# A fused attention, experts and transformer kernel: the second attention's keys and values, its memory, its top-k and three gathers rearranged

## The chip, the cores and the metric

The kernel runs on one core of one Trainium2 chip. The metric is the device time of one execution in microseconds (us), the median over runs. Engines are named as the profile names them: PE (matrix products), PEld (its weight loads), DVE (VectorE), ACT (ScalarE), POOL (GpSimd), SP (which issues DMAs).

## The reference

`x` is 2 x 1024 tokens of 256 channels, all float32. Cut to what matters, the program is:

```python
x = x + g0 * cross_attention(layernorm(x), ctx)      # 16 heads of 16, 154 keys per batch
x = x + g1 * moe(layernorm(x))                       # 64 experts, 8 per token, plus a shared one
# second attention: only the 204 queries with the highest mean cosine count
q_norm = q / jnp.linalg.norm(q, axis=-1, keepdims=True)
k_norm = k / jnp.linalg.norm(k, axis=-1, keepdims=True)
mean_scores = jnp.einsum('bhqd,bhkd->bhqk', q_norm, k_norm).mean(axis=-1)
_, top_idx = jax.lax.top_k(mean_scores, u)           # u = 1024 // 5 = 204, for each batch and head
attn = softmax(einsum('bhud,bhkd->bhuk', q_sel, k) / 4)
context = zeros.at[bidx, hidx, top_idx].set(attn @ v) # the other queries get zero
x = x + g * (context @ Wo.T + bo)
# then two layers of windowed attention (window 128, 8 heads of 64) and a gated feed-forward
```

(The gates and norms are in the code; ties at the 204th value go to the lower token number, as `top_k` does.)

## The kernel before

The stages follow one another, each a block of instruction streams, one per engine, ordered by semaphores. Between two stages every engine's queue drains, a barrier is passed, and each object `Core` that ends there clears its semaphores and adds a barrier of all engines (L64, L65).

- `setup` and the first attention (to 214 us), then `router` (L1219, to 329.9): routing for all tokens, and rows of `[token, routing weight, destination]` written to a DRAM table. At its end POOL issues six indirect gathers (L1402, `LEAD` = 6) that fetch the first six tiles of 128 rows into the ring `dp.xg` of eight tiles, with the indices in `dp.idxb`.
- `experts` (L1792, to 803.0): some 168 tiles, each the rows of one expert. Per tile PE transposes the rows (`psX`), multiplies by gate and up weights (`psG`), transposes the hidden rows (`psH`) and multiplies by the down weights (`psD`); ACT evicts and computes silu, DVE makes `hd` (L1942) and the weighted output `yo` (L1950) with its scatter index (L1952); POOL gathers tile g + 6 or so (L1867) and scatters output g (L1873). The functions `tiles` and `step` write out the first eight tiles, a loop over the rest, and a tail.
- `turn` (L417, 803 to 948): first the keys and values of the context. PE makes K (L570), V of the first 128 keys (L575), V of the other 26 keys (L581) and the squared norms (L588); DVE evicts them (`kT`, `ksq`, `vmain`, `vrest`, `kTl`; L710 to L731); POOL makes the constants and clears the targets (L511 to L537). Meanwhile SP loads the 8 expert outputs of each token, 1 MB for each of the 16 token tiles, into a ring of four `rows8` (L504). `add_rows` (L759) folds them, PE sums them with the old `x` in PSUM (L598 to L600), ACT writes `x` back (L660), DVE takes statistics (L763, L766), POOL and ACT normalise, PE transposes. After each fourth tile PE computes queries (L615), ACT evicts and squares, and PE computes the mean cosines `psR` (L627, L629): block b of 512 tokens goes to 32 partitions, 16 of them heads. `means` (L735 to L751) sits in slot i = 1 of DVE's loop.
- Selection, still in `turn`: `qn` and `rank` are 128 x 512, so each (batch, head) lies in two rows of 512. 26 rounds of MAX8 (L782) and MATCH_REPLACE8 (L785) take the best 204 of each row. Four DMAs bring the other half's list (`other`), a max with it reversed gives the best 204 of both, its minimum is the threshold `tau`, and counts and a scan settle ties. PE transposes the mask (L646), DVE writes `kept` (L815).
- `attend` (L831, to 1111.5) and `transformer` (L2107, to 1885.9).

DVE's loop in `turn` and the end of the rounds read:

```python
for i in range(NT + 1):
    if i < NT:
        add_rows(i)
    if i == 1:
        means()
    if 0 <= i - 1 < NT:
        statistics(i - 1)
dve.wait_ge(s_qn, NB)
```

## Time and profile before

| what | us |
|---|---|
| median of three timed runs | 1889.45 |
| lowest and highest | 1887.85, 1891.61 |
| the profiled execution's own time | 1887.77 |
| its span | 1885.9 |
| busy: PE, DVE, ACT, POOL | 1618.8 (86%), 1129.9 (60%), 907.5 (48%), 923.7 (49%) |
| `experts`, `turn`, `attend` (second), `transformer` | 473.1, 145.0, 163.5, 774.4 |

The span is the time from the first to the last recorded instruction of one execution; the device time holds 1.9 us more around it. Busy shares are averages over stages with different limits, so each stage is read by itself: which engine is busy, and what the others wait for. The granted clock (PEclk) is 1.0 for 2.4 GHz and 0.5 for 1.2 GHz.

### The profile page before, as it was taken

The numbers are of one execution on the slowest core, as the hardware profiler recorded it, in microseconds if no ns is written. First come the engines' busy times: TensorE is split into PE (matmuls) and PEld (weight loads), VectorE is DVE, ScalarE is ACT, GpSimd is POOL, SyncE is SP. The second block draws the span as 40 slices with busy tenths as digits, with TensorE's granted clock in tenths as the row PEclk, the third lists the DMA queues.
The fourth block names the chain that finished last, engine by engine and source line by source line (L and its number), as shares of the span: only waits on it lengthen the run. The fifth ranks groups of instructions, "written<-read, shape, count | busy, mean of one in ns | idle before, by whom it ended". The sixth has DMA issues, their size and how long they took to land. (4 is left out here: it accounts for less than half of the span.)

```text
span 1885.9 us, 35581 instructions
## 1 busy us (share of the span) xinstructions
PE 1618.8 (86%) x11276; PEld 1234.9 (65%) x11277; DVE 1129.9 (60%) x3244; ACT 907.5 (48%) x2119; POOL 923.7 (49%) x969
## 2 busy tenths in 40 slices
PE   5799797999999999866079966999999899999985
PEld 3577445677777777543057745788888788888874
DVE  4688487233333333274878856777777677777752
...
GB/s 80 126 148 147 137 52 37 164 221 216 190 216 194 150 175 229 113 268 89 2 93 2 2 103 1 1 1 2 1 1 90 24 75 1 1 1 1 2 1 45
DMA packets 84963, 160.47 MB, mean 85 GB/s; under 512 B 19372, under 2 KB 61408, under 8 KB 81760
## 3 DMA queue, kind: packets, MB, share of 16 engines
q1 hardware_dynamic: 66016, 103.69, 17.4%
...
## 5 line engine op out<-in xcount | busy, mean ns | idle before, releaser
L1900 PE MATMUL ex_psG<-dp_wgu,ex_xT 128*128 x672 | 244.7, 487 | 1.3 <-SPq L1832 0.8
L1942 DVE TENSOR_TENSOR ex_hd<-ex_sg,ex_psG 128x176 f32<-128x176 f32 x168 | 56.8, 338 | 282.1 <-ACT ex_sg L1930 282.1
L2307 POOL TENSOR_TENSOR tl_ta<-tl_ta,tl_tb 128x512 f32<-128x512 f32 x64 | 84.6, 1323 | 287.2 <-DVE tl_tb L2659 287.2
L1873 POOL DMA_INDIRECT moe_outs<-ex_yo,ex_idxs x168 | 165.9, 988 | 93.5 <-issue 53.3
L1867 POOL DMA_INDIRECT dp_xg<-moe_rows,dp_idxb x162 | 157.2, 970 | 50.0 <-issue 44.8
L1906 PE MATMUL ex_psD<-dp_wd,ex_hT 128*128 x672 | 172.6, 379 | 0.6 <-ACT ex_hT L1925 0.6
L1900 PEld LDWEIGHTS ex_psG<-dp_wgu,ex_xT 128*128 128x128 f32 x672 | 114.8, 190 | 65.5 <-issue 16.5
L1906 PEld LDWEIGHTS ex_psD<-dp_wd,ex_hT 128*128 128x128 f32 x672 | 127.7, 190 | 44.6 <-issue 0.8
L2547 ACT ACTIVATE tf_pm<-tf_pm,tl_nb,tl_rqk 128x256 f32<-128x256 f32 x256 | 151.0, 594 | 9.8 <-DVE tl_nb L2690 9.4
L1930 ACT ACTIVATE ex_sg<-ex_psG 128x176 f32<-128x176 f32 x168 | 53.3, 317 | 162.1 <-PE ex_psG L1900 162.1
L1920 ACT ACTIVATE ex_xT<-ex_psX 128x256 f32<-128x256 f32 x168 | 64.4, 383 | 132.7 <-PE ex_psX L1887 130.5
L2301 POOL TENSOR_TENSOR tf_pm<-tf_pm,tl_ri 128x1024 f32<-128x1024 f32 x64 | 126.1, 1989 | 4.1 <-DVE tl_ri L2697 4.1
L1077 ACT ACTIVATE ad_pT<-ad_psT 128x512 f32<-128x512 f32 x160 | 92.0, 595 | 69.4 <-PE ad_psT L985 69.4
L923 POOL TENSOR_TENSOR ad_xb<-keep_x_sb,at_gbo 128x256 f32<-128x256 f32 x32 | 23.4, 730 | 191.7 <-DVE keep_x_sb L1118 191.7
L104 PE MATMUL tl_psS<-tl_hnT,tf_w_hi 128*128 128x256 f32 (+1 forms) x384 | 112.6, 293 | 1.8 <-DVE tl_hnTl L2735 1.8
L2322 POOL TENSOR_TENSOR tl_rqk<-tl_sc,keep_minus_half 128x8 f32<-128x8 f32 x64 | 107.9, 1686 | 6.0 <-DVE tl_sc L2727 5.2
L106 PE MATMUL tl_psS<-tl_hnT,tf_w_lo 128*128 128x256 f32 (+1 forms) x384 | 109.8, 286 | 0.0
L105 PE MATMUL tl_psS<-tl_hnTl,tf_w_hi 128*128 128x256 f32 (+1 forms) x384 | 109.4, 285 | 0.0
L1134 DVE TENSOR_REDUCE ad_mx<-ad_psS 128x4 f32<-128x512 f32 x128 | 81.8, 684 | 28.8 <-PE ad_psS L947 28.8
L104 PE MATMUL tl_psA<-ea_wqkv_hi,tl_hT 128*128 128x512 f32 x192 | 84.3, 439 | 16.0 <-POOL tl_xm L2288 6.5
L2683 DVE CUSTOM_DVE_ANT_0 tf_pm<-tl_psS,tf_mask 128x256 f32<-128x256 f32 x256 | 93.0, 420 | 6.3 <-PE tl_psS L2467 6.1
L2407 PE MATMUL tl_psE<-tf_w,tf_hid 128*128 128x256 f32 (+1 forms) x384 | 95.0, 392 | 1.1 <-DVE tf_hid L2673 1.1
(417 smaller groups left out, 4441.3 us busy)
## 6 DMA issues: line engine op xcount, KB each, us to landing
...
```

The source lines that it names most:

```text
L104: pe.matmul(out, ah, bh, start=(first and n == 0), stop=False)
L105: pe.matmul(out, ah, bl, start=False, stop=False)
L106: mm = pe.matmul(out, al, bh, start=False, stop=(last and n == len(parts) - 1))
L1867: pool.indirect_dma_start(out=xg[:, t.s, :], out_offset=None, in_=dp.rows, in_offset=bass.IndirectOffsetOnAxis(ap=idxb[:, t.s:t.s + 1], ax ...
L1873: pool.indirect_dma_start(out=dp.outs, out_offset=bass.IndirectOffsetOnAxis(ap=idxs[:, u.s:u.s + 1], axis=0), in_=yo[:, u.s, :], in_offset ...
L1900: mm = pe.matmul(psG[:, a.par, 0:2 * EI], xT[:, a.par, k, :], wgu[:, bass.ds(expert_a % RING, 1), k, :], start=(k == 0), stop=(k == KC - 1))
L1906: mm = pe.matmul(psD[:, d.par, 0:D], hT[:, d.par, k, :], wd[:, bass.ds(expert_d % RING, 1), k, :], start=(k == 0), stop=(k == 1))
L2301: pool.tensor_tensor(pm[:, p.s % 2, heads, :], pm[:, p.s % 2, heads, :], ri[:, p.s % 2, heads, None].to_broadcast([P, IC, 2 * P]), ALU.mul ...
L2322: pool.tensor_tensor(rqk[:, a.s % 2, heads], sc[:, heads], keep.power[:, 0:HEADS], ALU.pow).then_inc(s_rq, 1)
L2407: mm = pe.matmul(psE[:, t * D:(t + 1) * D], hid[0:n, k, t * P:(t + 1) * P], tf.w2[0:n, k, :], start=(k == 0), stop=(k == FC - 1))
L2547: ins = act.activation(pm[:, t.s % 2, s, :], pm[:, t.s % 2, s, :], ACT.Exp, bias=nb[:, s:s + 1], scale=rqk[:, t.s % 2, HEADS + s:HEADS + s ...
L2683: ins = dve.tensor_tensor_reduce(pm[:, a.s % 2, s, :], scores_of(s), mask, 1.0, 3 * MASKED, ALU.add, ALU.max, mx[:, s:s + 1])
```

## The change

Four things are changed; the numbers of tiles, the products and their precision stay.

1. **Keys and values.** A new object `Context` holds `kT`, `kTh`, `kTl`, `ksq`, `kn`, the masks and selectors. `experts` gets the code: POOL makes `hmask` and DVE all other constants and clears at the start, ahead of the tiles; after its last tile PE makes K, V and the norms in the PSUM tiles of the experts, DVE and ACT evict them. `turn` starts with `reciprocal(kn)` on DVE; the rest of `means` is spread over slots 2, 3 and 4.
2. **Memory.** One tile `dp.store` holds the experts' weights and rows, then `rows8`, then four tiles of `transformer`. `Dispatch` lives to the end of the program, `Context` to the end of `turn`.
3. **Selection by quarters.** `qn`, `rank`, `work` are 128 x 256: each (batch, head) in four rows. After the rounds, a neighbour's list comes by two transposes, a copy that swaps the halves, and two transposes back (`exchange`, `exchanged`); a max gives the best 204 of both, eight levels of (max, min) sort them, and a second exchange gives the best 204 of four. The tie count goes over PE with the 0/1 matrices `family` and `senior`, which POOL builds.
4. **Gathers.** `router` issues three (`FIRST`), `experts` the next three at its start.

```diff
@@ program and attention @@
-            outs = mixture(nc, keep, A, ahead)
+            dp = Dispatch(Core(nc, mem, "dp"), nc)
+            router(nc, keep, A, dp, ahead)
...
+            with ExitStack() as inner:
+                kv = Context(Core(nc, inner, "kv"))
+                experts(nc, keep, A, dp, ahead, kv, krest, vmain, vrest, gbo)
+                turn(nc, keep, ahead, dp, kv, layer, qT, kmain, krest, kept)
@@ router, the end of POOL's stream; experts, POOL @@
-            for g in range(LEAD):
+            for g in range(FIRST):
...
-                if t.live and not (isinstance(t.i, int) and t.g < LEAD):
+                if t.live and not (isinstance(t.i, int) and t.g < FIRST):
@@ experts, DVE ahead of its tiles @@
+            dve.memset(vrest[:].rearrange("p b g j d -> p (b g j d)"), 0.0).then_inc(s_kz, 1)
+            dve.memset(vmain[:].rearrange("p b h d -> p (b h d)"), 0.0).then_inc(s_kz, 1)
+            dve.memset(kv.ksel[:].rearrange("p m b u h -> p (m b u h)"), 0.0)
+            dve.memset(kv.qsel[:].rearrange("p m u h -> p (m u h)"), 0.0)
+            for part in krest:
+                dve.memset(part[:].rearrange("p b k h w -> p (b k h w)").bitcast(F32), 0.0)
+            dve.tensor_reduce(kv.lane[:], keep.ident[:].rearrange("p (a h) -> p h a", h=H), AX.X, ALU.add)
+            dve.tensor_scalar(kv.gident[:], keep.ident[:], keep.gates[:, 2:3], None, ALU.mult)
...
@@ experts, PE behind its tiles @@
+            pe.wait_ge(s_ahead, 16 * ahead.LOADS)
+            pe.wait_ge(s_h, STEPS * loops)
+            for m in range(KC):
+                for k in range(KC):
+                    mm = pe.matmul(psG[:, m, 0:B * KEYS], wkT[:, k, m * P:(m + 1) * P], ctxT[:, k, :],
+                                   start=(k == 0), stop=(k == KC - 1))
+            mm.then_inc(kv.s_kv, 1)
...
@@ turn, DVE @@
+            dve.reciprocal(kn[:], kn[:]).then_inc(s_ks, 1)
...
-                if i == 1:
-                    means()
+                if i in (2, 3, 4):
+                    (unit_keys, means, selectors)[i - 2]()
@@ turn, SP @@
-            sp.wait_ge(s_top, 1 + ROUNDS)
-            for g in range(NB):
-                sp.dma_start(other[g * RW:(g + 1) * RW, :],
-                             top[(g ^ 1) * RW:((g ^ 1) + 1) * RW, :]).then_inc(s_ex, 16)
@@ turn, PE behind the rounds @@
+            def exchange(level, source):
+                for k, width in enumerate((P, TOPQ - P)):
+                    mm = pe.transpose(psT[0:width, 0, k * P:(k + 1) * P], source[:, k * P:k * P + width],
+                                      keep.ident[:])
+                mm.then_inc(s_ex, 1)
+                pe.wait_ge(s_exe, level + 1)
+                for k, width in enumerate((P, TOPQ - P)):
+                    mm = pe.transpose(psT[:, 1, k * P:k * P + width], topT[0:width, k, :],
+                                      keep.ident[0:width, 0:width])
+                mm.then_inc(s_back, 1)
@@ turn, DVE behind the rounds @@
+            exchanged(0)
+            dve.tensor_tensor(net[:, 0, 0:TOPQ], top[:, 0:TOPQ], psT[:, 1, TOPQ - 1::-1],
+                              ALU.max).then_inc(s_net, 1)
+            done, at, span = 2, 0, QW // 2
+            while span >= 1:
+                dve.wait_ge(s_net, done)
+                old, new = (net[:, side, :].rearrange("p (a u s) -> p a u s", u=2, s=span) for side in (at, 1 - at))
+                dve.tensor_tensor(new[:, :, 0, :], old[:, :, 0, :], old[:, :, 1, :], ALU.max).then_inc(s_net, 1)
+                dve.tensor_tensor(new[:, :, 1, :], old[:, :, 0, :], old[:, :, 1, :], ALU.min).then_inc(s_net, 1)
+                done, at, span = done + 2, 1 - at, span // 2
+            exchanged(1)
-            dve.tensor_tensor(merged[:], top[:, 0:TOPQ], other[:, TOPQ - 1::-1], ALU.max).then_inc(s_sel, 1)
+            dve.tensor_tensor(merged[:], net[:, 0, PAD:QW], psT[:, 1, TOPQ - 1::-1], ALU.max).then_inc(s_sel, 1)
```

PE's stream where `experts` ends and `turn` starts, before (`ah_all` holds the context and its weights; the last product of `experts` stands ahead of the branch of L1797):

```order
L1906 MATMUL ex_psD<-dp_wd,ex_hT 128x256
L1797 UNCONDITIONAL_BRANCH
L565 UNCONDITIONAL_BRANCH
L570 MATMUL tu_psQ<-ah_all 128x308 x4
L575 MATMUL tu_psT<-ah_all 128x256 x4
L581 MATMUL tu_psC<-ah_all 26x256 x16
L588 MATMUL tu_psR<-tu_ksq,tu_hblk 128x308 x2
L598 MATMUL tu_psC<-tu_rows,tu_gident 128x256
```

The same place in the changed program (lines are its own; `dp_store` takes the place of `dp_wd` and `tu_rows`):

```order
L1892 MATMUL ex_psD<-dp_store,ex_hT 128x256
L1903 MATMUL ex_psG<-ah_all 128x308 x4
L1908 MATMUL ex_psH<-ah_all 128x256 x4
L1913 MATMUL ex_psX<-ah_all 26x256 x16
L1921 MATMUL ex_psD<-kv_ksq,kv_hblk 128x308 x2
L1773 UNCONDITIONAL_BRANCH
L560 UNCONDITIONAL_BRANCH
L568 MATMUL tu_psC<-dp_store,kv_gident 128x256
```

The 26 products that make K, V and the norms moved from behind the stage's end to ahead of it; the first product of `turn` is now the sum of a token tile.

DVE's stream at the start of `turn`, before:

```order
L705 UNCONDITIONAL_BRANCH
L710 TENSOR_SCALAR tu_kT<-tu_psQ,ah_all 128x308 x2
L714 TENSOR_TENSOR tu_ksq<-tu_kT 128x616
L717 TENSOR_TENSOR at_vmain<-tu_psT,ah_all 128x32x16
L723 TENSOR_TENSOR at_vrest<-tu_psC,ah_all 26x8x16 x4
L729 TENSOR_REDUCE tu_pmask<-tu_hmask 128x2
L731 TENSOR_TENSOR tu_kTl<-tu_kT,tu_kTh 128x616
L759 TENSOR_TENSOR tu_rows<-tu_rows 128x1024
L759 TENSOR_TENSOR tu_rows<-tu_rows 128x512
L759 TENSOR_TENSOR tu_rows<-tu_rows 128x1024
L759 TENSOR_TENSOR tu_rows<-tu_rows 128x512
L735 RECIPROCAL tu_kn<-tu_kn 128x616
```

And changed:

```order
L689 UNCONDITIONAL_BRANCH
L691 RECIPROCAL kv_kn<-kv_kn 128x616
L721 TENSOR_TENSOR dp_store<-dp_store 128x1024
L721 TENSOR_TENSOR dp_store<-dp_store 128x512
L721 TENSOR_TENSOR dp_store<-dp_store 128x1024
L721 TENSOR_TENSOR dp_store<-dp_store 128x512
L725 BN_STATS keep_ln_st<-keep_x_sb 128x6
L728 BN_AGGR keep_ln_mv<-keep_ln_st 128x2
L721 TENSOR_TENSOR dp_store<-dp_store 128x1024
L721 TENSOR_TENSOR dp_store<-dp_store 128x512
L695 TENSOR_TENSOR kv_kn<-kv_kn,kv_kT 128x616
```

The evictions are gone from here; the reciprocal stands ahead of the first rows, and the product with `kT` behind the third tile's fold.

DVE's stream behind the last round, before, to the threshold and the tie counts:

```order
L782 MAX tu_top<-tu_work 128x8
L789 TENSOR_TENSOR tu_merged<-tu_top,tu_other 128x204
L791 TENSOR_REDUCE tu_tau<-tu_merged 128x1
L793 TENSOR_SCALAR tu_more<-tu_top,tu_tau 128x208
L794 TENSOR_SCALAR tu_more<-tu_other,tu_tau 128x208
L795 TENSOR_SCALAR tu_same<-tu_other,tu_tau,tu_later 128x208
L797 TENSOR_SCALAR tu_rows<-tu_rank,tu_tau 128x512
```

And changed, to the third of the eight levels:

```order
L744 MAX tu_top<-tu_work 128x8
L759 MEMSET tu_net 128x52
L755 COPY tu_topT<-tu_psT 128x128
L755 COPY tu_topT<-tu_psT 76x128
L761 TENSOR_TENSOR tu_net<-tu_top,tu_psT 128x204
L767 TENSOR_TENSOR tu_net<-tu_net 128x128
L768 TENSOR_TENSOR tu_net<-tu_net 128x128
L767 TENSOR_TENSOR tu_net<-tu_net 128x2x64
L768 TENSOR_TENSOR tu_net<-tu_net 128x2x64
L767 TENSOR_TENSOR tu_net<-tu_net 128x4x32
L768 TENSOR_TENSOR tu_net<-tu_net 128x4x32
```

Where the first row behind the last MAX8 waited for a DMA, it is now copies of transposed lists, and 16 more rows of (max, min) follow before the second exchange.

## Rows read from the trace of the kernel before

**Rows 1.** Windows by stage: window, length, busy us per engine, PEclk, DMA share, GB/s.
```profile
329.90:803.00 473.10, 459.74 (x2016) 324.84 (x2016) 149.10 (x672) 166.05 (x505) 323.64 (x331) 0.98 0.59 186
803.00:948.00 145.00, 63.94 (x248) 37.42 (x248) 98.34 (x178) 33.26 (x72) 51.12 (x84) 0.76 0.31 117
...
1111.50:1885.90 774.40, 683.14 (x5304) 584.74 (x5304) 523.87 (x1572) 443.73 (x1121) 397.65 (x361) 0.95 0.07 21
```

**Rows 2.** The queues' drains ending `router` (L1226): ns min/median/max, first and last start.
```profile
L1226 POOLq DRAIN  x1: 7787/7787/7787, 321.2 to 321.2; - x1
...
L1226 DVEq DRAIN  x1: 785/785/785, 324.4 to 324.4; - x1
```

**Rows 3.** Tile dp_xg, 315 to 345 us, same columns, and issue to landing.
```profile
L1402 POOL DMA_INDIRECT dp_xg<-moe_rows,dp_idxb x6: 942/946/1247, 319.1 to 325.7; - x6
...
DMA to landing us min/median/max: 3.0/3.0/3.3
```

**Rows 4.** Waits, 315 to 345 us: total us, times, longest us.
```profile
POOL moe_outs L1873 <- DVE ex_idxs L1952: 9.2, 1, 9.2
```

**Rows 5.** Groups by line and shape, VectorE, whole run: busy us, mean ns, idle before.
```profile
L745 DVE MEMSET tu_later<- 32x1 f32 x2 | 0.1, 59 | 0.1
L1625 DVE MEMSET ro_gtop<- 128x64 f32 x1 | 0.1, 112 | 0.1
```

**Rows 6.** Timeline of VectorE at the start of `experts`: start us, us, instruction, idle before.
```profile
336.27 0.34 DVE L1942 TENSOR_TENSOR ex_hd<-ex_sg,ex_psG 128x176 f32<-128x176 f32 x1 [11.14 <-ACT ex_sg L1930]
```

**Rows 7.** POOL's drain at the end of `experts` (L1797), columns as rows 2.
```profile
L1797 POOLq DRAIN  x1: 3014/3014/3014, 798.7 to 798.7; - x1
```

**Rows 8.** Windows inside `turn`, columns as rows 1.
```profile
803.00:813.20 10.20, 8.65 (x52) 5.62 (x52) 4.30 (x10) 2.75 (x4) 7.24 (x20) 0.85 0.90 360
813.20:823.70 10.50, 4.69 (x12) 3.01 (x12) 10.12 (x16) 0.77 (x2) 0.00 (x0) 0.81 0.64 234
823.70:873.00 49.30, 37.01 (x145) 24.10 (x146) 36.34 (x62) 21.62 (x51) 41.49 (x58) 0.94 0.58 217
...
896.60:935.30 38.70, 0.00 (x0) 0.00 (x0) 36.90 (x76) 0.00 (x0) 0.00 (x0) 0.50 0.00 0
935.30:948.00 12.70, 1.09 (x4) 0.71 (x4) 6.64 (x15) 0.00 (x0) 0.00 (x0) 0.50 0.04 9
```

**Rows 9.** Groups by line and shape, 803 to 950 us, columns as rows 5, with releaser.
```profile
L782 DVE MAX8 tu_top<-tu_work 128x8 f32<-128x512 f32 x25 | 17.4, 695 | 0.9
L785 DVE MATCH_REPLACE8 tu_work<-tu_top,tu_work 128x512 f32<-128x512 f32 x24 | 16.2, 675 | 0.0
...
L763 DVE BATCH_NORM_STATS2 keep_ln_st<-keep_x_sb 128x6 f32<-128x256 f32 x16 | 6.8, 422 | 10.8 <-ACT keep_x_sb L660 10.8
...
L735 DVE RECIPROCAL tu_kn<-tu_kn 128x616 f32<-128x616 f32 x1 | 4.0, 3996 | 0.0
L570 PE MATMUL tu_psQ<-ah_all 128*128 128x308 f32 x8 | 3.8, 646 | 8.4 <-PEq L65 8.4
L776 DVE RECIPROCAL tu_qn<-tu_qn 128x512 f32<-128x512 f32 x1 | 3.4, 3352 | 19.6 <-ACT tu_qn L691 19.6
```

**Rows 10.** Tile tu_rows, 800 to 830 us: issue to landing.
```profile
DMA to landing us min/median/max: 4.8/4.9/8.9
```

**Rows 11.** VectorE, whole run, by line and shape: narrow MAX8, narrow elementwise.
```profile
L2776 DVE TENSOR_TENSOR tl_hT0l<-tl_psE,tl_hT 128x128 fp32r<-128x128 f32 x32 | 9.3, 291 | 3.3 <-ACT tl_hT L2620 3.3
...
L1641 DVE MAX8 ro_top<-ro_sfc 128x8 f32<-128x64 f32 x16 | 2.1, 209 | 0.0
```

**Rows 12.** Timeline of VectorE behind the last round: start us, us, instruction.
```profile
934.55 0.69 DVE L782 MAX8 tu_top<-tu_work 128x8 f32<-128x512 f32 x1
939.09 0.37 DVE L789 TENSOR_TENSOR tu_merged<-tu_top,tu_other 128x204 f32<-128x204 f32 x1 [3.85 <-DMA tu_other<-tu_top]
...
946.76 0.42 DVE L815 COPY at_kept<-tu_psT 128x256 f32<-128x256 f32 x1 [1.27 <-PE tu_psT L646]
```

**Rows 13.** A window in `transformer`, columns as rows 1.
```profile
1816.00:1823.00 7.00, 6.14 (x35) 5.48 (x36) 2.67 (x6) 4.62 (x10) 2.55 (x2) 0.53 0.01 2
```

More of the change, by code:

```diff
@@ L414, in _, with turn @@
             block_diagonal(dve, 0)
-def turn(nc, keep, ahead, outs, layer, qT, kmain, krest, vmain, vrest, gbo, kept):
+def turn(nc, keep, ahead, dp, kv, layer, qT, kmain, krest, kept):
     NB = 4
@@ L798, in _ @@
             dve.wait_ge(s_sel, 3)
-            dve.tensor_reduce(count[:, 0:1], more[:].rearrange("p a n -> p (a n)"), AX.X, ALU.add)
-            dve.tensor_reduce(count[:, 1:2], same[:], AX.X, ALU.add).then_inc(s_sel, 1)
+            dve.tensor_tensor_scan(place[:], unit[:], equal[:], 0.0, ALU.mult, ALU.add).then_inc(s_cnt, 1)
             dve.wait_ge(s_sel, 4)
-            dve.tensor_tensor_scan(place[:], unit[:], equal[:], 0.0, ALU.mult, ALU.add)
-            dve.tensor_scalar(above[:], rank[:], tau[:, 0:1], None, ALU.is_gt)
@@ L812, in _ @@
-            dve.wait_ge(s_sel, 8)
+            dve.tensor_reduce(count[:, 0:1], above[:], AX.X, ALU.add)
+            dve.wait_ge(s_cnt, 1)
+            dve.tensor_copy(count[:, 1:2], place[:, QW - 1:QW]).then_inc(s_cnt, 1)
+            dve.wait_ge(s_cnt, 3)
+            dve.tensor_copy(before[:], psC[:, 0, 0:1]).then_inc(s_cnt, 1)
+            dve.wait_ge(s_cnt, 4)
+            dve.tensor_scalar(place[:], place[:], before[:, 0:1], float(TOPQ), ALU.add, ALU.is_le).then_inc(s_cnt, 1)
+            dve.wait_ge(s_cnt, 5)
@@ L1932, in _ @@
             tiles(act, dp, step, (0, 1, 2), 2)
+            act.wait_ge(kv.s_ke, 1)
+            act.activation(kv.kTs[0][:], kv.kT[:], ACT.Identity).then_inc(kv.s_kp, 1)
+            act.wait_ge(kv.s_kv, 3)
+            for m in range(KC):
+                act.activation(kv.kn[:, m, :], psD[:, m, 0:B * KEYS], ACT.Sqrt)
         @block.vector
```

367 lines of the change are left out of this document (188 added, 179 removed).

## The prediction

> **What bounds the kernel now.** I read the windows by stage first. `experts` is bound by PE: 459.7 of 473.1 us busy at a granted clock of 0.98 [rows 1]. `turn` is bound by no engine as a whole: 145.0 us, with PE busy 63.9 and DVE 98.3 [rows 1]. So the ends of `router` and `experts` and the inside of `turn` have to be read by place.
>
> At the end of `router` POOL's queue drain runs from 321.2 for 7.8 us, to 329.0, while DVE's ends at 325.2 [rows 2]. The six gathers are issued from 319.1 to 325.7, and one lands 3.0 us after its issue [rows 3]: the drain ends with the landing of the last. At the end of `experts` it is POOL again: its drain ends at 801.7 [rows 7], and PE has been idle 8.4 us when it makes the first K product [rows 9].
>
> Inside `turn` I read five windows [rows 8]. From 803.0 to 813.2 K and V are made, and the first rows are folded only behind them. From 813.2 to 823.7 DVE is busy 10.1 of 10.5 us: two tiles' folds and `means`. From 823.7 to 873.0 the loop runs; DVE is busy 36.3 of 49.3 and waits 10.8 us for ACT's `x` [rows 9]. From 896.6 to 935.3 DVE runs the rounds alone, 36.9 of 38.7, and PE does nothing. From 935.3 to 948.0 DVE is busy only 6.6 of 12.7: it waits 3.85 us for the exchanged lists [rows 12]. DVE ends the two last windows.
>
> **Three gathers at the end of `router`.** The issues of rows 3 are (325.7 − 319.1)/5 = 1.3 us apart. Without the last three the drain ends 3 x 1.3 = 3.9 us earlier, at 325.1; DVE's at 325.2 then ends last [rows 2], with a little for the hand-off. **Gain 3.6**, at most 3.8, at least 1.5 if the drain costs something besides the landing. The three gathers go to POOL's queue in `experts`, behind two short selects on `hmask` and ahead of the first scatter, for which POOL waits 9.2 us [rows 4]; 3 x 1.3 fit in it. That wait is their cover.
>
> **Constants on DVE at the start of `experts`.** Six clears hold 4 x 1024 + 256 + 128 = 4480 elements. Two memsets of DVE give (112 − 59)/(64 − 1) = 0.84 ns per element and about 58 ns fixed [rows 5]: 4480 x 0.84 + 6 x 58 = 4.1 us. The nine short instructions behind them (reduce, scale, five memsets of ones, copy, reduce) are 0.06 to 0.3 us each, overlapping a little: 0.5 to 1.2. So DVE is held 4.6 to 5.3 us, and must then still load its loop's registers, for which I put 1.5 to 2 without a row. Before, its first `hd` came 6.4 us after the stage's start [rows 6]; now it comes up to 1 us later. PE waits for that product, and the stage is PE's, so it passes through. **Loss 0.8**; bounds 0 (the registers load in time) and 2.
>
> The Trainium skill, "VectorE: DVE Perf Modes", "Zero memsets can be issued as uint32 (trn2)", says a memset takes one cycle per element whatever the dtype, which with the 0.96 GHz of its "Specifications" is 4.7 us for the 4480 against my 3.8 and would make this loss about 1.7.
>
> **K and V at the end of `experts`.** The PE work moves into the time in which the last outputs are scattered. From the first K product to the last eviction it took 10.2 us in `turn`, at a clock of 0.85 [rows 8]; K alone 3.8 us [rows 9]. Behind the last tile PE comes at full clock, and K shrinks towards half: I take 9.0. PE ends its tiles at 803.0 − 8.4 = 794.6, so DVE ends at 803.6, where POOL's drain ended at 801.7 [rows 7]. What followed the drain took 1.3 us (block's end and two objects' barriers); one barrier goes, about 0.4. The stage then ends near 805.0: **2.0 later**, bounds 1.5 and 3.1 (the 10.2 kept).
>
> In exchange, `turn` starts with nothing to make. SP issues the rows at its start and the first land after 4.8 us [rows 10]: first fold at +5.3 instead of +10.2, **gain 4.9**. `reciprocal(kn)` (4.0 us [rows 9]) runs while DVE waits for those rows. What is left of `means` is 10.5 less four adds of rows, 6.6, less 4.0: 2.6, and 0.4 for six more selectors. These 3.0 us lie in slots 2 to 4, and some of DVE's 10.8 us of waiting takes them up: I credit 4.6 of the 6.6. If nothing of the 3.0 is hidden it is 3.6, if all, 6.6. Sum for this part: +2.0 − 4.9 − 4.6 = **−7.5**; bounds −4 (where the loop becomes bound by the rows' arrival, 4.8 to 8.9 us behind their issue [rows 10]) and −9.
>
> **The tail of the queries.** The cosines are eight products of 256 columns per block instead of four of 512: the same columns, more weight loads. **Loss 0.4**, bounds 0 and 1.5.
>
> **Selection by quarters.** `reciprocal` of 512 took 3.35 and of 616 4.00 us [rows 9], 6.2 ns per element; 256 take 1.8. With the product, which also halves its columns, **gain 1.85**.
>
> The rounds: (934.55 − 896.6)/25 = 1.52 us each [rows 8, 12]. MAX8 takes 695 ns at 512 columns [rows 9] and 209 at 64 [rows 11]: 1.085 ns per column on a fixed 140, so 417 at 256. MATCH_REPLACE8, 675 at 512 [rows 9], comes to 407 by the same slope. A round saves 278 + 268 = 546 ns; 25 of them and the 26th MAX8: **gain 13.9**, bounds 13 and 15.
>
> The Trainium skill, "VectorE: DVE Perf Modes", "The TRN2 errata — SBUF-src ops pay a fixed extra latency per instruction", speaks against narrow tiles: each instruction pays a fixed price, and 512 elements or more are advised; its form for a float32 add, (N + 151)/0.96 ns, gives 424 at 256 columns, a round that saves 533 and a sum 0.3 us smaller. The trace agrees that a fixed price is there: 209 ns at 64 columns is not an eighth of 695 [rows 9, 11].
>
> Behind the last MAX8: before, 935.24 to 947.18 [rows 12], 11.9 us. Now four trips over PE, each two transposes; the trip with four transposes kept DVE waiting 1.27 [rows 12], so I take 1.0 each, 4.0. Four copies and 16 instructions of the network at 0.29 [rows 11] are 1.2 and 4.7. Two maxima and `tau` at 0.37 [rows 12]: 1.1. Then the ties: DVE was busy 6.64 in this window [rows 8], 5.9 behind `tau`, at 512 columns; at 256 about 3.4, with a PE trip for the counts (0.8) and the last one (0.8 or so): 4.9. Together 15.9: **loss 3.9**. Bounds 2.5 (instructions overlap) and 7 (strided operands or the trips dearer: PE has been idle for 38 us and its clock is 0.50 [rows 8]).
>
> **Two barriers more** (`Context` and `Dispatch`, at the ends of `turn` and of the program): about 0.5 each, by the 1.3 above. **Loss 1.0**, bounds 0.8 and 1.5.
>
> **Memory** moves nothing in time by itself.
>
> **Sum:** −3.6 + 0.8 − 7.5 + 0.4 − 1.85 − 13.9 + 3.9 + 1.0 = −20.75. The profiled execution took 1887.77 us, 1.9 more than its span of 1885.9; so 1867.0 for an execution like it. The median of the timed runs is 1.7 above it: **1868.7**. A measurement of this kernel can tell about 0.2% (3.8 us) from no change; all bounds at their worst at once, +2.1 + 1.2 + 3.5 + 1.1 + 0.9 + 3.1 + 0.5 = 12.4, still leave 8 us.
>
> **Rivals.**
> - *The selection's end is dear.* Operands of pairs and single elements 2 apart at the last levels, and reversed copies, could take twice the time of the dense 0.29: 16 x 0.29 + 4 x 0.29 = 5.8, and cold trips 2 more. 1868.7 + 8 = 1876.5. For: no row shows such strides. Against: MAX8 and the narrow adds follow the count of their elements alone [rows 11]. Chance 0.13.
> - *K and V at a low clock.* If PE's clock falls in the tail (its tiles come with gaps there, and it was 0.85 over the window in `turn` [rows 8]), the products take up to 5 us more, and `turn` starts near 810: 1873.5. Against: 0.98 over `experts` [rows 1]. Chance 0.10.
> - *POOL held by DVE.* Three gathers stand beside 5 us of DVE's clears; if POOL can issue none until these end, the third lands near 5 + 4 + 3 = 12 us after the stage's start, when PE is at its fourth tile or so: 2 us, 1870.7. Chance 0.05. The Trainium skill, "SBUF — State Buffer", "SBUF: two separate sides", has such a lock: an SBUF port that DVE and POOL share, held during DVE's float32 copies from SBUF to SBUF, keeps POOL from writing descriptors; by it two of the instructions here, the scale and the copy, would hold POOL, well under 1 us, and no run here shows it yet.
> - *More gain in the loop.* If rows come as fast as DVE folds them, queries and folds interleave better and all of `means` is hidden, 6 more: 1862.7. Chance 0.08.
> - *Slower, in `transformer`.* Its code is the same, but all its work starts 20 us earlier against the clock. A stretch at 0.53, as 1816 to 1823, with PE busy 6.1 of 7.0 us [rows 13], costs up to half, 3.4 us. Now 0.95 is granted over 774.4 us [rows 1]. The change's gain is gone at six more such stretches, 41 us, and 0.2% is lost at eight. For: the clock depends on PE's gaps, which a shift can move. Against: `transformer`'s gaps come from its own waits. Chance 0.02.
>
> **How the numbers follow.** The forecast has 0.62. The range takes the sum of likely errors of its terms, about 6 us to either side, and reaches to the first two rivals: 1861 to 1878. Faster by over 0.2% (below 1885.7): all but the last rival and small mishaps, 0.96; within 0.2%: 0.02; slower: 0.02.
>
> **What would show it.** Right: the windows of the new `turn` give 1.0 us per round or a little less, a first fold 5 us after its start, some 16 us from the last MAX8 to `kept`; POOL's drain in `router` about 4 us long; PE's K products right behind the last `psD`. Wrong: PE waiting for `hd` or for gathers over 2 us more at the start of `experts`; DVE's evictions of K and V later than 10 us behind the last tile; instructions of the network at 0.5 us; a lower granted clock in `transformer`.

## The result and the profile after

The changed kernel takes 1862.79 us (median of four runs, 1859.68 to 1864.06), the kernel before 1890.53 (four runs, 1887.85 to 1893.16). The ratio taken for the two is 0.9865, interval 0.985 to 0.988; these two medians alone give 0.9853, and two later comparisons on one chip gave 0.987 and 0.9867. The forecast was 1868.7, the range 1861 to 1878. The profiled execution of the changed kernel took 1862.87 us, its span 1861.1; against the span of 1885.9 before, 24.8 us are gone.

The windows by stage of the changed kernel (window, length, busy us per engine, PEclk, DMA share, GB/s; `experts`, `turn`, `attend`, `transformer`) answer to [rows 1]:

```profile
326.40:803.50 477.10, 466.20 (x2068) 329.82 (x2068) 158.77 (x697) 168.86 (x509) 327.86 (x337) 0.99 0.59 186
803.50:925.50 122.00, 57.95 (x238) 36.80 (x238) 81.87 (x191) 29.58 (x68) 44.63 (x69) 0.77 0.37 138
925.50:1089.00 163.50, 143.13 (x1600) 107.73 (x1600) 127.24 (x272) 97.15 (x161) 29.83 (x49) 0.95 0.09 28
1089.00:1861.00 772.00, 680.20 (x5304) 582.36 (x5304) 523.71 (x1573) 444.57 (x1121) 398.02 (x361) 0.96 0.07 22
```

`router` ends 3.5 us earlier, `experts` is 4.0 longer, `turn` 23 shorter (145.0 before). The last row was not foreseen: `transformer`, whose code is the same, is 2.4 shorter by these windows. From drain to drain it is 3.5 shorter: the last windows hold the end of the program too, 0.4 us longer now, and that of [rows 1] was cut 0.7 us late.

**The end of `router`.** The queues' drains at its end, POOL's and DVE's (ns min/median/max, first and last start), answer to [rows 2]:

```profile
L1202 POOLq DRAIN  x1: 5296/5296/5296, 321.0 to 321.0; - x1
...
L1202 DVEq DRAIN  x1: 785/785/785, 325.6 to 325.6; - x1
```

POOL's drain now ends at 326.3, DVE's at 326.4: both end together, and POOL holds nothing any more.

**The start of `experts`.** VectorE's timeline there (start us, us, instruction, idle before):

```profile
328.11 0.91 DVE L1974 MEMSET at_vrest<- 128x1024 f32 x1 [1.76 <-POOL ex_hd L1836]
329.18 0.91 DVE L1975 MEMSET at_vmain<- 128x1024 f32 x1 [0.16 <-issue]
...
333.77 0.16 DVE L1988 TENSOR_REDUCE kv_pmask<-kv_hmask 128x2 f32<-128x8 f32 x1
335.12 0.34 DVE L1960 TENSOR_TENSOR ex_hd<-ex_sg,ex_psG 128x176 f32<-128x176 f32 x1 [1.18 <-issue]
```

The clears and constants hold DVE from 328.11 to 333.93, 5.8 us; the loop's registers take 1.18 more. The first `hd` starts 8.7 us after the last drain, against 7.3 before (336.27 less the drain's end at 329.0 [rows 2, 6]). POOL's timeline beside them shows the gathers:

```profile
329.69 0.95 POOL L1844 DMA_INDIRECT dp_store<-moe_rows,dp_idxb  x1 [1.29 <-issue]
330.95 0.94 POOL L1844 DMA_INDIRECT dp_store<-moe_rows,dp_idxb  x1 [0.30 <-issue]
332.20 0.95 POOL L1844 DMA_INDIRECT dp_store<-moe_rows,dp_idxb  x1 [0.30 <-issue]
```

They are 1.25 us apart, beside four clears of 1024 elements: DVE's clears do not hold POOL. PE waits for `hd`, and its clock falls. Windows of two us, the changed kernel:

```profile
333.00:335.00 2.00, 0.27 (x3) 0.03 (x1) 0.69 (x8) 0.60 (x2) 1.09 (x2) 1.00 0.52 160
335.00:337.00 2.00, 1.48 (x5) 0.88 (x6) 0.40 (x2) 0.38 (x1) 0.00 (x0) 0.83 0.35 98
337.00:339.00 2.00, 2.00 (x6) 1.32 (x5) 0.28 (x2) 0.32 (x1) 0.00 (x0) 0.50 0.00 0
```

PE does 0.27 us of work from 333 to 335, at full clock, and then the clock falls: at 337 to 339, 10.6 to 12.6 us after the last drain, when PE has work without a gap, 0.50 is granted, the lower level of 1.2 GHz. Before, the grant was back at 1.00 some 10 us after the last drain and stayed there (windows of one us, the kernel before):

```profile
338.00:339.00 1.00, 1.00 (x4) 0.58 (x3) 0.00 (x0) 0.00 (x0) 0.00 (x0) 0.79 0.00 0
339.00:340.00 1.00, 1.00 (x6) 0.82 (x5) 0.40 (x2) 0.32 (x1) 0.00 (x0) 1.00 0.00 0
```

In the changed kernel it stays at 1.00 only from about 13 us after it. So the wait costs more than its own length: the sixth `hd` comes 23.6 us after the last drain (23.4 and 23.5 in two more profiles), against 21.3 before.

**The end of `experts`.** The timeline of the changed kernel:

```profile
793.99 2.24 PE L1903 MATMUL ex_psG<-ah_all 128*128 128x308 f32 x8
...
802.06 0.79 DVE L2014 TENSOR_TENSOR kv_kTl<-kv_kT,kv_kTh 128x616 fp32r<-128x616 f32 x1
...
803.76 4.00 DVE L691 RECIPROCAL kv_kn<-kv_kn 128x616 f32<-128x616 f32 x1 [0.90 <-PEq L65]
...
808.32 1.95 DVE L721 TENSOR_TENSOR dp_store<-dp_store 128x1024 f32<-128x1024 f32 x2 [0.55 <-DMA dp_store<-moe_outs]
```

K takes 2.24 us where it took 3.8 and PE waited 8.4 before it [rows 9]. `reciprocal` lies wholly in DVE's wait for the first rows; the first fold follows the last drain by 5.4 us.

**Selection.** Groups by line and shape, VectorE, the end of `turn` (busy us, mean ns, idle before, releaser), answer to [rows 9, 11]:

```profile
L744 DVE MAX8 tu_top<-tu_work 128x8 f32<-128x256 f32 x25 | 10.7, 428 | 0.9
L747 DVE MATCH_REPLACE8 tu_work<-tu_top,tu_work 128x256 f32<-128x256 f32 x24 | 9.8, 408 | 0.0
L767 DVE TENSOR_TENSOR tu_net<-tu_net 128x128 f32<-128x128 f32 x8 | 2.3, 292 | 0.3
...
L738 DVE RECIPROCAL tu_qn<-tu_qn 128x256 f32<-128x256 f32 x1 | 1.8, 1753 | 17.6 <-ACT tu_qn L675 17.6
```

And the timeline behind the last round, which answers to [rows 12]:

```profile
909.55 0.43 DVE L744 MAX8 tu_top<-tu_work 128x8 f32<-128x256 f32 x1
...
910.82 0.49 DVE L755 COPY tu_topT<-tu_psT 128x128 f32<-128x128 f32 x2 [0.78 <-PE tu_psT L618]
...
912.40 0.29 DVE L767 TENSOR_TENSOR tu_net<-tu_net 128x128 f32<-128x128 f32 x1
912.61 0.28 DVE L768 TENSOR_TENSOR tu_net<-tu_net 128x128 f32<-128x128 f32 x1
...
918.56 0.37 DVE L771 TENSOR_TENSOR tu_merged<-tu_net,tu_psT 128x204 f32<-128x204 f32 x1 [0.69 <-PE tu_psT L623]
...
924.37 0.42 DVE L792 COPY at_kept<-tu_psT 128x256 f32<-128x256 f32 x1 [0.78 <-PE tu_psT L637]
```

From the end of the last MAX8 to the end of `kept` it is 14.8 us, against 11.9 before. An instruction of the network is 0.29 long, but the next starts 0.21 or 0.32 behind it: two take 0.53, not 0.58, and all 16 take 4.2. A trip over PE keeps DVE waiting 0.7 to 0.8.

### The profile page after: what moved, and what is told of

It is laid out like the page before. It is cut to its first block and busy times, and to the rows that moved or that the text cites. A ratio compares the mean times of both kernels' runs of the same rounds, so it can differ in the third digit from the quotient of the medians.

```text
span 1861.1 us, 35697 instructions
## 1 busy us (share of the span) xinstructions
PE 1617.2 (87%) x11318; PEld 1237.1 (66%) x11319; DVE 1122.0 (60%) x3282; ACT 907.5 (49%) x2119; POOL 919.1 (49%) x957
## 5 line engine op out<-in xcount | busy, mean ns | idle before, releaser
L1886 PE MATMUL ex_psG<-dp_store,ex_xT 128*128 x672 | 245.0, 487 | 0.9 <-SPq L1809 0.4
L1844 POOL DMA_INDIRECT dp_store<-moe_rows,dp_idxb x165 | 160.5, 973 | 56.2 <-issue 49.7
L1892 PE MATMUL ex_psD<-dp_store,ex_hT 128*128 x672 | 173.4, 381 | 0.6 <-ACT ex_hT L1938 0.6
L1892 PEld LDWEIGHTS ex_psD<-dp_store,ex_hT 128*128 128x128 f32 x672 | 128.2, 191 | 45.2 <-issue 1.3
L1886 PEld LDWEIGHTS ex_psG<-dp_store,ex_xT 128*128 128x128 f32 x672 | 114.6, 190 | 64.0 <-issue 15.1
L2615 ACT ACTIVATE dp_store<-dp_store,tl_nb,tl_rqk 128x256 f32<-128x256 f32 x256 | 151.2, 595 | 9.6 <-DVE tl_nb L2758 9.1
L2369 POOL TENSOR_TENSOR dp_store<-dp_store,tl_ri 128x1024 f32<-128x1024 f32 x64 | 126.2, 1991 | 3.9 <-DVE tl_ri L2765 3.9
L900 POOL TENSOR_TENSOR ad_xb<-keep_x_sb,at_gbo 128x256 f32<-128x256 f32 x32 | 23.4, 731 | 191.6 <-DVE keep_x_sb L1095 191.6
L2751 DVE CUSTOM_DVE_ANT_0 dp_store<-tl_psS,tf_mask 128x256 f32<-128x256 f32 x256 | 93.0, 420 | 5.9 <-PE tl_psS L2535 5.6
L2475 PE MATMUL tl_psE<-dp_store 128*128 128x256 f32 (+1 forms) x384 | 95.0, 392 | 1.1 <-DVE dp_store L2741 1.1
```

The lines of the kernel that those rows point to most:

```text
L1844: pool.indirect_dma_start(out=xg[:, t.s, :], out_offset=None, in_=dp.rows, in_offset=bass.IndirectOffsetOnAxis(ap=idxb[:, t.s:t.s + 1], ax ...
L1886: mm = pe.matmul(psG[:, a.par, 0:2 * EI], xT[:, a.par, k, :], wgu[:, bass.ds(expert_a % RING, 1), k, :], start=(k == 0), stop=(k == KC - 1))
L1892: mm = pe.matmul(psD[:, d.par, 0:D], hT[:, d.par, k, :], wd[:, bass.ds(expert_d % RING, 1), k, :], start=(k == 0), stop=(k == 1))
L2369: pool.tensor_tensor(pm[:, p.s % 2, heads, :], pm[:, p.s % 2, heads, :], ri[:, p.s % 2, heads, None].to_broadcast([P, IC, 2 * P]), ALU.mul ...
L2475: mm = pe.matmul(psE[:, t * D:(t + 1) * D], hid[0:n, k, t * P:(t + 1) * P], tf.w2[0:n, k, :], start=(k == 0), stop=(k == FC - 1))
L2615: ins = act.activation(pm[:, t.s % 2, s, :], pm[:, t.s % 2, s, :], ACT.Exp, bias=nb[:, s:s + 1], scale=rqk[:, t.s % 2, HEADS + s:HEADS + s ...
```

## The experiments

Every experiment is compared below with the changed kernel by its ratio to the kernel before on the same chip, and by its own profile. Three profiles of the changed kernel (after, again, changed_third) and two of the kernel before (before and before_again) give means of stages and stretches; medians of different runs can come from different chips, ratios do not; where a number of this part has no row, it is read from these, from the last drain of one stage to the last drain of the next. Two of the runs, before_again and late_transformer, are one execution each and have no ratio.

### The changed kernel once more

> The changed kernel once more. Theory: the 3.5 us that the transformer took less than before and the 1.2 us that the first attention took more belong to the program (its work meets the clock at another phase): here both stages come out within 0.5 us of the first profile of the changed kernel (transformer 763.2 us, end of the first attention 1.2 us later than before). Rival: they vary from execution to execution: they differ by 1 to 4 us from it.

1862.22 us, ratio 0.987 [0.9854, 0.9887]. `transformer` is 761.4 us long from drain to drain, against 762.0 in the first profile and 765.5 before: its gain came back. (The 763.2 of the expectation is not counted from drain to drain.) Against the expectation, the 1.2 us of the first attention do not belong to the program: its end is at 214.4 us here and in the first profile, but at 213.7 in the third, and at 213.3 and 214.4 in the two of the kernel before. The query tail, from the last statistics to `reciprocal` of `qn`, differs between two executions of the same program, 17.8 and 20.4 us. Windows over the last cosines, of the first profile:

```profile
869.00:873.00 4.00, 2.29 (x18) 1.23 (x18) 0.00 (x0) 2.68 (x6) 0.00 (x0) 1.00 0.00 0
877.00:883.00 6.00, 2.69 (x18) 1.03 (x16) 0.28 (x1) 2.79 (x5) 0.00 (x0) 1.00 0.00 0
```

And of this one:

```profile
870.00:874.00 4.00, 3.06 (x13) 1.19 (x9) 0.00 (x0) 1.74 (x4) 0.00 (x0) 0.70 0.00 0
878.00:882.00 4.00, 2.40 (x12) 1.28 (x14) 0.00 (x0) 1.46 (x3) 0.00 (x0) 0.65 0.00 0
```

Here PE works with short gaps; full clock is granted through the whole stretch in one execution and 0.65 to 0.70 in part of the other. 2 to 3 us of any comparison of `turn` may be this.

### All six gathers back in `router`

```diff
-FIRST = 3
+FIRST = LEAD
```

> Six gathers in the router again, all else as changed. Theory: the router ends 3.8 us later, the start of the experts does not get shorter by more than 0.5 us, so the whole is 3.3 to 3.8 us slower than the changed kernel. Rival: the three gathers at the start of the experts cost there what they saved (POOL's queue or VectorE's clears hold them): the whole is within 1 us of the changed kernel.

1865.72 us, 0.9888 [0.9871, 0.9904]. `router` is 115.8 us again (112.3 on the mean of the changed kernel, 115.8 before), and `experts` is 475.8, against 476.1: the three gathers are worth 3.5 us, and cost nothing where they now stand.

### The constants spread over the first tiles

```diff
+                if isinstance(a.i, int):
+                    for _ in range(2 if a.live else 3):
+                        if pending:
+                            pending.pop(0)()
...
-            dve.memset(vrest[:].rearrange("p b g j d -> p (b g j d)"), 0.0).then_inc(s_kz, 1)
...
+            pending = [
+                lambda: dve.memset(vrest[:].rearrange("p b g j d -> p (b g j d)"), 0.0).then_inc(s_kz, 1),
...
```

> VectorE's clears and constants spread over the first tiles of the experts: three ahead of the first product, two behind each later one. Theory: they delayed the first product by 1.4 us and, with PE's clock falling in that wait, the second by another 1.1; the first product comes 1 to 1.5 us earlier, the steady tiles 1.5 to 2.5 us earlier, the whole 1.5 to 2.5 us faster than the changed kernel. Rival: the start is set by the weights and rows that arrive, and by the clock alone: no change over 0.5 us.

1859.26 us, 0.9853 [0.9837, 0.9869]. VectorE's timeline at the start of `experts`:

```profile
332.40 0.91 DVE L1980 MEMSET at_krest<- 128x1024 f32 x1 [0.16 <-issue]
333.98 0.34 DVE L1960 TENSOR_TENSOR ex_hd<-ex_sg,ex_psG 128x176 f32<-128x176 f32 x1 [0.67 <-ACT ex_sg L1943]
```

The first `hd` waits for ACT again, 7.3 us after the last drain, and the sixth comes at 21.3: both as before the change. So it was the block of constants ahead of the loop that cost 1.4 us at the first and 2.2 at the sixth tile. `experts` is 474.8 against 476.1: about 1 us of the 2.2 is missing behind the sixth tile. From the sixth `hd` to the end of the last down product it takes 443.4 to 444.8 us in the 14 profiles, and 444.8 is this one; in the two later runs with spread constants it takes 444.0 and 443.6, so the loss is not shown to belong to the edit. By the medians 3 us are gained, by the stage 1.3.

### Another order at the end of `experts`

```diff
             dve.tensor_tensor(kv.ksq[:], kT[:], kT[:], ALU.mult).then_inc(s_ksq, 1)
+            dve.tensor_scalar(gbo[:], ahead.bo[:], keep.gates[:, 1:2], None, ALU.mult)
+            dve.wait_ge(kv.s_kp, 1)
+            dve.tensor_tensor(kv.kTs[1][:], kT[:], kv.kTs[0][:], ALU.subtract)
             dve.wait_ge(s_kz, 7)
...
-            dve.tensor_scalar(gbo[:], ahead.bo[:], keep.gates[:, 1:2], None, ALU.mult)
-            dve.wait_ge(kv.s_kp, 1)
-            dve.tensor_tensor(kv.kTs[1][:], kT[:], kv.kTs[0][:], ALU.subtract)
```

> At the end of the experts VectorE makes the scaled bias and the low part of the keys ahead of the values, in its wait for PE. Theory: VectorE's last eviction ends the stage (802.9 against POOL's 801.5), so the stage ends 0.9 to 1.2 us earlier and ScalarE's norms or POOL's drain end it. Rival: POOL's drain or the barriers end it anyway: no change over 0.3 us.

1862.37 us, 0.9875 [0.9858, 0.9891]. The drains ending `experts`, first of the changed kernel, then of this one:

```profile
L1773 POOLq DRAIN  x1: 3259/3259/3259, 798.2 to 798.2; - x1
...
L1773 DVEq DRAIN  x1: 1985/1985/1985, 800.9 to 800.9; - x1
L1773 ACTq DRAIN  x1: 761/761/761, 801.1 to 801.1; - x1
```

```profile
L1773 POOLq DRAIN  x1: 3259/3259/3259, 795.1 to 795.1; - x1
...
L1773 DVEq DRAIN  x1: 1637/1637/1637, 797.1 to 797.1; - x1
L1773 ACTq DRAIN  x1: 761/761/761, 798.0 to 798.0; - x1
```

In the changed kernel DVE ends at 802.9, POOL at 801.5 and ACT at 801.9: DVE is last by 1.0. Here DVE ends at 798.7, ACT at 798.8 and POOL at 798.4. The stage ends 7.7 us behind the end of its last down product instead of 8.7 (7.05 before). That 1.0 can't be told apart in the whole time.

### Keys and values back in `turn`

The products, evictions and ACT's steps are moved back to the start of `turn`; `reciprocal(kn)` goes into slot 1 of DVE's loop, and `unit_keys`, `means` and `selectors` stay in 2, 3, 4.

```diff
-                if i in (2, 3, 4):
-                    (unit_keys, means, selectors)[i - 2]()
+                if i in (1, 2, 3, 4):
+                    (inverse, unit_keys, means, selectors)[i - 1]()
...
             wqT = ahead.wqT
+            wkT, wvT, ctxT = ahead.wkT, ahead.wvT, ahead.ctxT
+            for m in range(KC):
+                for k in range(KC):
+                    mm = pe.matmul(psQ[:, m, 0:B * KEYS], wkT[:, k, m * P:(m + 1) * P], ctxT[:, k, :],
+                                   start=(k == 0), stop=(k == KC - 1))
...
```

> Keys and values made at the start of turn again, their constants left at the start of the experts, reciprocal in slot 1 of the row loop, the other parts of the means in slots 2 to 4. Theory (the prediction's terms): the experts end 1.5 to 3 us earlier, the first fold comes 5 us later behind that, the reciprocal's 4 us fall into the loop: the whole is 6 to 8 us slower than the changed kernel. Rival: the row loop is bound by PE and ScalarE behind the first tiles and takes the reciprocal up: only 2 to 4 us slower.

1868.42 us, 0.9903 [0.9888, 0.9918], 6 us above the changed kernel. VectorE's timeline at the start of `turn`:

```profile
803.94 0.98 DVE L726 TENSOR_SCALAR kv_kT<-tu_psQ,ah_all 128x308 f32<-128x308 f32 x2 [12.06 <-PE tu_psQ L568]
...
811.15 4.00 DVE L780 TENSOR_TENSOR dp_store<-dp_store 128x1024 f32<-128x1024 f32 x4
815.07 3.99 DVE L750 RECIPROCAL kv_kn<-kv_kn 128x616 f32<-128x616 f32 x1
```

The rows have landed when the evictions end, and the first folds start at once. `experts` is 1.8 shorter, the first fold comes 6.9 later in `turn`, the row loop is 1.8 longer and the query tail 0.5: 7.5 us for the two stages. The loop grew by 1.8 only, though the 4.0 of `reciprocal` lie in it: DVE waits 9.0 us in it, against 10.7 to 11.6 in the profiles of the changed kernel, and none of that for rows.

### The keys' means in one piece

```diff
-            dve.reciprocal(kn[:], kn[:]).then_inc(s_ks, 1)
-
             def unit_keys():
+                dve.reciprocal(kn[:], kn[:]).then_inc(s_ks, 1)
                 dve.wait_ge(s_ks, 1)
...
-                if i in (2, 3, 4):
-                    (unit_keys, means, selectors)[i - 2]()
+                if i == 1:
+                    unit_keys()
+                    means()
+                    selectors()
```

> Reciprocal, product, means and selectors in one piece in slot 1, keys and values still made in the experts. Theory: 4.0 us of reciprocal come out of the wait for the first rows, and the 3.0 us of the rest delay the loop: 4 to 7 us slower than the changed kernel, all of it between the first fold and the last statistics (55.2 to 56.6 us now). Rival: the loop's later waits take them up: under 2 us.

1866.46 us, 0.9888 [0.9873, 0.9903]. VectorE's timeline in `turn`:

```profile
805.64 1.95 DVE L720 TENSOR_TENSOR dp_store<-dp_store 128x1024 f32<-128x1024 f32 x2 [5.37 <-DMA dp_store<-moe_outs]
...
809.98 4.00 DVE L692 RECIPROCAL kv_kn<-kv_kn 128x616 f32<-128x616 f32 x1
...
817.03 0.42 DVE L724 BATCH_NORM_STATS2 keep_ln_st<-keep_x_sb 128x6 f32<-128x256 f32 x1
```

DVE now waits 5.37 us with nothing to do, and the first statistics come 7.0 us after the start of `reciprocal`. The row loop takes 60.4 us against 55.2 to 56.6 in the three profiles of the changed kernel, 4.7 more than their mean: the 4.0 of `reciprocal`, which no longer lies in that first wait, and 0.7 more, which this run does not divide between the rest in one piece and longer waits.

### Selection by halves

The selection, its cosines, selectors and exchange through four DMAs are those of the kernel before; the rest is changed.

```diff
-        qn = c.sb("qn", [P, QW])
-        rank = c.sb("rank", [P, QW])
-        work = c.sb("work", [P, QW])
+        qn = c.sb("qn", [P, W])
+        rank = c.sb("rank", [P, W])
+        work = c.sb("work", [P, W])
...
+            sp.wait_ge(s_top, 1 + ROUNDS)
+            for g in range(NB):
+                sp.dma_start(other[g * RW:(g + 1) * RW, :],
+                             top[(g ^ 1) * RW:((g ^ 1) + 1) * RW, :]).then_inc(s_ex, 16)
...
```

> Selection in rows of 512 as before, with the exchange by DMA, all else as changed. Theory: reciprocal and rank 1.9 us longer, 25 rounds of 1.52 instead of 0.98 us 13.3 longer, the part behind the last MAX8 2.6 us shorter: 12.6 us slower than the changed kernel, nothing else moves but by the clock. Rival: part of the gain came from elsewhere in turn: under 11 us.

1876.31 us, 0.9934 [0.9919, 0.995], some 13 us above the changed kernel. Its groups, VectorE, end of `turn`:

```profile
L713 DVE MAX8 tu_top<-tu_work 128x8 f32<-128x512 f32 x25 | 17.4, 695 | 0.9
...
L707 DVE RECIPROCAL tu_qn<-tu_qn 128x512 f32<-128x512 f32 x1 | 3.4, 3354 | 23.8 <-ACT tu_qn L645 23.8
```

`qn` to the first MAX8 is 1.86 longer, the 25 rounds 13.3, the part from the last MAX8's start to `kept` 2.6 shorter: 12.6 together. The query tail was 24.0 us in this profile, with 0.50 granted from 868 to 876.

### Both small edits together, twice

The spread constants and the other order at the end, in one kernel:

> Both edits that helped by themselves: VectorE's constants spread over the first tiles, and its evictions at the end in the other order. Theory: the two touch different ends of the stage and add up, 2.2 us at the start (less what the weights take back, 0.5 to 1) and 1.0 at the end: 2 to 3 us faster than the changed kernel. Rival: the loads of weights bind behind the start, so only the 1.0 at the end is left.

1858.50 us, 0.9839 [0.9826, 0.9853]; `experts` is 472.8, against 476.1 and 472.4 before the change.

> The version with both edits, on the same chip as the changed kernel. Theory: 2 to 4 us faster than the changed kernel here too, from the experts' stage alone (472.8 against 475.7 us in profiles). Rival: the earlier difference was between chips or runs: within 1 us.

1859.37 us, 0.9851 [0.9832, 0.987]; `experts` 471.7. Beside it on the same chip the changed kernel:

> The changed kernel beside the next one, on the same chip. Theory: 1860 to 1864 us, its transformer between 761 and 765 us and none of its 32 copies of shifted rows over 0.4 us (the two profiles of the kernel before have one of 1.33 us).

1861.78 us, 0.9867 [0.9849, 0.9886]. The two edits give `experts` 3.3 and 4.4 us back, where 2.2 + 1.0 were to be expected from them singly; in the second run PE was at full clock from 6.5 us after the last drain on, and the sixth `hd` came at 20.3 instead of 21.3. The whole is 2.4 us shorter on the same chip, and the intervals of these two overlap. Both edits together have the lowest medians here, by about what can be told.

### Why is `transformer` shorter?

Two runs asked whether it is the difference of two executions, and whether its later or earlier start matters. The first is the kernel before, once more:

> The kernel before once more, for its stages alone. Theory: the 3.5 us by which the transformer was shorter with the change are a difference between executions: here the transformer takes 761 to 764.5 us, as in the profiles of the changed programs. Rival: the change (its tiles in the shared store, its start against the clock) made the transformer shorter: here it takes 765 to 766 us again.

1889.27 us, `transformer` 765.7, against 765.5 in the first profile: not a difference of executions. The second holds `kept` back by writing the same copy six times in a row:

```diff
+            for n in range(6):
+                dve.wait_ge(s_sel, 5 + n)
+                dve.tensor_copy(kept[:].rearrange("p (a t) h -> p t a h", t=2),
+                                psT[:, 0, 0:2 * P].rearrange("p (t a h) -> p t a h", t=2, h=H)).then_inc(s_sel, 1)
```

> The changed kernel with its last copy of the mask made six times in a row, each behind the one before, so that the second attention and the transformer start about 2.3 us later. Theory: both stages keep their lengths (164.0 to 164.5, 761.4 to 764.4 us) and the delay comes out at the end as it went in. Rival: the transformer's length follows its start against the clock: it leaves that range.

1867.37 us; `turn` is 3.2 us longer than the mean of the changed kernel, `transformer` 764.7, just outside the range that was expected without an effect, and most of what the change had gained there. But its length does not grow with a later start: `transformer` took 762.4 us in the run with another order at the end (started 3 us earlier), 763.8 and 764.4 with both edits (3 and 5 earlier), 764.4 with six gathers (3.5 later), 761.4 with keys and values back (5.5 later) and 762.7 with halves (15 later).

Places can be named. The first is a copy. VectorE's timeline of the kernel before, and POOL's there:

```profile
1327.88 1.33 DVE L2706 COPY tl_hs<-tl_xm 128x128 f32<-128x128 f32 x1
```

```profile
1327.85 1.28 POOL L2307 TENSOR_TENSOR tl_ta<-tl_ta,tl_tb 128x512 f32<-128x512 f32 x1 [6.35 <-DVE tl_tb L2659]
```

The same two in the changed kernel:

```profile
1305.59 0.23 DVE L2774 COPY tl_hs<-tl_xm 128x128 f32<-128x128 f32 x1
```

```profile
1305.72 1.29 POOL L2375 TENSOR_TENSOR tl_ta<-tl_ta,tl_tb 128x512 f32<-128x512 f32 x1 [6.13 <-DVE tl_tb L2727]
```

Before, the copy starts 0.03 us behind POOL's product and ends 0.08 behind its end; in the changed kernel it starts 0.13 ahead and takes 0.23. The long copy is there in both profiles of the kernel before, and the stretch between the two statistics around it is 1.4 us longer before, 20.6 against 19.2. Of the 32 copies (median 218 ns) a second one took 0.42 and 0.63 us in these two profiles, where it started 0.93 and 0.72 us behind POOL's product; in the three profiles of the changed kernel none is over 0.23. In all 14 profiles six copies started inside such a product, and all six ended 0.08 us behind its end.

The Trainium skill, "SBUF — State Buffer", section "Who interferes with whom", says that DVE, in a mode that takes two ports, and POOL exclude each other for a whole instruction, and that whoever issues first has it; the trace agrees, with 1.33 against 0.23 us. What shifted the copy by these 0.16 us against POOL was not tried.

Of the other 2.2 of the 3.6 us of `transformer`, 1.4 lie at two places near its end: between the 30th and 31st of those copies, 22.0 to 22.5 us before against 21.3 to 21.4, and behind the last copy, 25.1 against 24.7. At the first of these, [rows 13] show 0.53 granted before. The same seven us, from 705 us after the last drain ahead of `transformer`, in the changed kernel, with six gathers and with `kept` held back:

```profile
1794.20:1801.20 7.00, 6.94 (x53) 6.54 (x50) 2.17 (x5) 5.00 (x11) 1.90 (x1) 0.78 0.00 1
```

```profile
1797.60:1804.60 7.00, 6.49 (x36) 6.09 (x33) 1.69 (x4) 4.33 (x10) 1.89 (x1) 0.52 0.00 1
```

```profile
1796.00:1803.00 7.00, 6.42 (x38) 6.02 (x35) 1.69 (x4) 4.34 (x11) 1.89 (x1) 0.52 0.00 1
```

The four changed versions with 0.51 to 0.59 there (these two and both edits, twice) needed 22.6 to 23.1 us between the two copies, and their `transformer` 763.8 to 764.7; the eight profiles with 0.76 to 0.84 needed 21.2 to 21.5, and 761.4 to 762.7. At the last place, the seven us from 742, the four had 0.54 to 0.57 and the eight 0.69 to 0.79. So what the held-back start cost, it cost in the main at these two places, at a lower clock. That is the mechanism which the prediction's rival on `transformer` named, and against the kernel before it works in the change's favour. It is not a whole account: the second profile of the kernel before had 0.79 there and still needed 22.0. What moves the clock there was not tried, and 0.8 us stay open, of which the second long copy holds at most 0.4.

PE's clock was also at half for 43.3 and 43.6 us of the first 71 before and for 38.6 to 41.0 in the three profiles of the changed kernel, but halves had 43.3 with a `transformer` of 762.7, so this is no account of it.

## Why the prediction was right where it was, and where it was not

The means of three profiles after less those of two before, beside the terms of the sum:

| term | predicted us | measured us |
|---|---|---|
| three gathers at the end of `router` | −3.6 | −3.5 |
| constants at the start of `experts` | +0.8 | +2.2 |
| K and V: end of `experts` and first fold | +2.0 − 4.9 | +1.7 − 6.0 |
| row loop without the means | −4.6 | −3.8 |
| query tail | +0.4 | −1.1 (between −2.0 and +0.6) |
| `qn` and `rank` | −1.85 | −1.9 |
| rounds, 26th MAX8 included | −13.9 | −13.6 |
| behind the last MAX8 | +3.9 | +2.9 |
| two barriers more | +1.0 | +0.9 |
| `transformer` | 0 | −3.6 |
| first stages and the middle of `experts` | 0 | +0.1 |
| sum | −20.75 | −25.7 |

- **The gathers** held in size and cover: all six back costs 3.5 us in `router` and nothing in `experts`. The rival that POOL is held by DVE fell with the 1.25 us between its gathers.
- **The constants** were mis-sized. DVE was held 5.8 us, not 4.6 to 5.3, while the registers took 1.2 instead of 1.5 to 2, so the first `hd` came 1.4 late. The clears are 0.91 us long, as forecast, but start 1.07 apart, which the sum had no term for. What the step left out besides was PE's clock: in two of the three profiles it fell to 0.50 when PE waited, in the third it had stayed there, and in all three it was at 1.00 for good only 12.6 to 13.4 us after the last drain instead of 9.5, so that the loss grew to 2.2 by the sixth tile. With the constants spread both are as before.
- **K and V.** Their direction and their end held: DVE is last, as forecast, and PE at full clock makes K in 2.24 us. The sum of this step does not come out of its terms, though: 803.6 + 1.3 − 0.4 is 804.5, a stage that ends 1.5 later and not 2.0; 1.7 was measured between the drains. The first fold gains a little more, as it counts the barrier that the prediction took off the end of `experts`. Taken back alone, they cost 7.5 us in the two stages and 6 in the whole. The rival of a low clock there fell.
- **The row loop** was credited 0.8 too much. DVE still waits 10.7 to 11.6 us in it, 0.5 to 1.4 of them for rows, against 10.8 before, all for ACT's `x` [rows 9]: the waiting did not shrink, so the 3.0 us of means left in slots 2 to 4 were not hidden in it, and 3.8 came, near the 3.6 that the prediction gave for nothing hidden. DVE is busy 4.0 us less in the loop, the length of `reciprocal`, and with the means in one piece the loop is 4.7 longer: most of the gain is `reciprocal` in the wait for the first rows. The rival that gains 6 more fell.
- **The query tail.** The +0.4 can't be read out of the runs. The tail took 17.8 us in two profiles of the changed kernel, at 1.00 throughout, and 20.4 in the third, at 0.83; before it took 19.8 and 19.9, at 0.91.
- **Selection.** `qn` and the rounds are right to 0.3 us: MAX8 takes 428 ns for 417, MATCH_REPLACE8 408 for 407. The second is luck: by the slope that the prediction names, MATCH_REPLACE8 would come to 675 − 256 x 1.085 = 397, and the gain to 14.2, against 13.6 measured. The form for a float32 add that the prediction took from the Trainium skill, "VectorE: DVE Perf Modes", "The TRN2 errata — SBUF-src ops pay a fixed extra latency per instruction", gives 424 for 256 columns, nearer to MAX8's 428 than the slope's 417. Behind the last MAX8 the term was 1.0 too large: the 16 instructions of the network overlap and take 4.2 us instead of 4.7, and a trip over PE is 0.7 to 0.8 instead of 1.0; the ties took 5.5 instead of 4.9. The bound of 2.5 for overlapping instructions was the better end; the rival of a dear end fell.
- **`transformer`** is the step that failed: "its code is the same" was taken for no change, with a rival only on the slower side. It became 3.6 us shorter, of which 1.4 is shown at the copy, 1.4 lies at two places near the end, where the clock differs between versions, and 0.8 is not explained. The time lies 6 us below the forecast for this reason first, then by the query tail's clock, the fold and the selection's end, less the constants and the row loop. The terms of the table make 5.0 of the 6; the rest is that the forecast counted 1.7 us from a profiled execution to the median, more than it turned out to be.

The time fell into the range, 1.8 us above its lower end, with misses in both directions: some 7.6 us more gain than forecast, 3.6 of it in `transformer`, where the forecast had put nothing, and some 2.7 less. That the total stayed inside is luck in part.
